# Tile-shape order, norm products and weight-load order in the local attention of a fused two-layer block

**Trace summary.** How to read it: one execution, slowest core, us unless ns; L and a number is a source line. 1 busy time by engine, 2 the same in 40 slices (tenths; PEclk the granted TensorE clock), 3 DMA queues, 4 the chain that set the end, 5 groups by cost and what they waited for, 6 DMA issues and landing times.

```text
span 204.8 us, 3980 instructions; the slowest of 8 cores (201.2 to 204.8 us)
## 1 busy us (share of the span) xinstructions
PE 187.7 (92%) x1392; PEld 119.4 (58%) x1392; DVE 142.5 (70%) x406; ACT 126.5 (62%) x294; POOL 60.5 (30%) x70
## 2 busy tenths in 40 slices
PE   6999999995989999999999988999998999997871
PEld 2585655664667766665555766856784544363440
DVE  2593997786247885989757655544566379999992
ACT  3247253489291297685449889465876684974681
POOL 2019341044060000234433264600000003778920
PEclk9999999997999999999999999999999999999997
DMA  6944239992000000212321100000000000000001
GB/s 121 300 175 178 102 79 243 297 306 60 0 3 3 3 0 3 104 51 104 111 96 32 26 3 2 3 0 3 0 0 0 0 0 0 3 5 0 0 0 51
DMA packets 5155, 12.65 MB, mean 62 GB/s; under 512 B 880, under 2 KB 1424, under 8 KB 4880
## 3 DMA queue, kind: packets, MB, share of 16 engines
q1 hardware_dynamic: 5136, 12.41, 20.0%
HBM read 6.87 MB, written 0.26 MB: 35 GB/s over the span
## 4 chain that ended last, share of the span: by engine, by line
PE 72%; DVE 14%; issue 5%; ACT 4%; POOL 3%; DMA 2%; SPq 0%; DVEq 0%; ACTq 0%; POOLq 0%
PE banks L531 6%; PE banks L618 5%; PE banks L451 4%; PE banks L432 4%; PE banks L695 4%; PE banks L591 4%; PE banks L710 3%; PE banks L811 3%; PE banks L671 3%; PE banks L548 3%; PE banks L473 3%; PE banks L516 3%; PE banks L474 3%; PE banks L563 2%; DVE heads L1551 2%
## 5 line engine op out<-in xcount | busy, mean ns | idle before, releaser
L1608 POOL TENSOR_TENSOR QK<-QK,swapped 128x512 f32<-128x512 f32 x16 | 20.2, 1270 | 56.1 <-DMA swapped<-sines 56.0
L1010 ACT ACTIVATE MS<-MS,fnm 128x128 f32<-128x128 f32 x64 | 24.9, 390 | 4.8 <-DVE fnm L1289 4.8
L1634 POOL TENSOR_TENSOR MS<-MS,frs 128x512 f32<-128x512 f32 x16 | 16.5, 1039 | 36.0 <-DVE frs L1295 35.9
L1289 DVE CUSTOM_DVE_ANT_0 MS<-banks,W,qn 128x128 f32<-128x128 f32 x64 | 18.3, 346 | 10.0 <-PE banks L531 10.0
L976 ACT ACTIVATE squares<-banks 128x512 f32<-128x512 f32 x16 | 9.6, 598 | 19.4 <-DVE sines L1258 19.4
L1372 DVE TENSOR_REDUCE nmax<-banks 128x4 f32<-128x1024 f32 x16 | 18.8, 1219 | 2.1 <-PE banks L671 2.0
L1077 ACT ACTIVATE PT<-banks 128x1024 f32<-128x1024 f32 x16 | 15.5, 1024 | 4.9 <-PE banks L695 4.9
L1021 ACT ACTIVATE PP<-banks 128x512 f32<-128x512 f32 x16 | 9.4, 589 | 11.5 <-PE banks L548 11.2
L1257 DVE TENSOR_TENSOR QK<-banks,rope 128x512 f32<-128x512 f32 x16 | 11.0, 687 | 6.6 <-PE banks L474 5.5
L1644 POOL TENSOR_TENSOR QK<-W,dt 128x512 f32<-128x512 f32 x3 | 3.1, 1047 | 39.3 <-ACT dt L1121 39.3
L451 PE MATMUL banks<-W 128*128 128x256 f32 x48 | 14.2, 418 | 0.4 <-DVE W L1209 0.4
(11 more groups left out here) (221 smaller groups left out, 422.6 us busy)
## 6 DMA issues: line engine op xcount, KB each, us to landing
swapped<-sines SPq DMA_DIRECT2D x32, 128.0 KB, 2.1
W<-w SPq DMA_DIRECT2D x1, 1562.0 KB, 18.3
W<-w SPq DMA_DIRECT2D x1, 1561.5 KB, 11.7
V<-V SPq DMA_DIRECT2D x8, 128.0 KB, 7.7
W<-w SPq DMA_DIRECT2D x1, 793.5 KB, 6.5
W<-w SPq DMA_DIRECT2D x1, 642.5 KB, 10.2
W<-w SPq DMA_DIRECT2D x1, 544.0 KB, 9.1
W<-w SPq DMA_DIRECT2D x2, 256.0 KB, 6.6
```

Source lines behind the costliest of these rows:

```text
L1010: m = A(P, P, ACT.Exp, scale=-1.0, bias=pair_rows(fnm, b, s)[:, i:i + 1], accum_out=pair_rows(fsum, b, s)[:, i:i + 1])
L1289: dve.tensor_tensor_reduce(pair(MS, b, s)[:, c], t[:, a:a + 128], wt("band")[:, i % 2 * 128:i % 2 * 128 + 128], qn[:, 2 * b + i % 2, h:h + ...
L1608: gp.tensor_tensor(QK[:, p, :, tokens(b)], QK[:, p, :, tokens(b)], swapped[:, b, k % NSIN, :, :], ALU.add)\
L1634: gp.tensor_tensor(P, P, pair_rows(frs, b, s - 1).unsqueeze(2).to_broadcast([128, 4, 128]), ALU.mult)\
```

**Starting point.**

- profiled execution, its time: 206.61 us
- span of its slowest core (all cores): 204.8 us (201.2 to 204.8)
- mean granted clock, the eight cores: 0.996 0.997 1.0 0.985 0.996 0.986 0.994 0.996
- their spans, us: 203.4 203.1 201.2 204.8 202.9 204.6 203.9 201.3
- TensorE busy: 187.7 us (92%)
- VectorE, ScalarE, GpSimd busy: 142.5, 126.5, 60.5 us
- chain that ended last: PE 72%, DVE 14%, issue 5%, ACT 4%, POOL 3%, DMA 2%
- `swapped<-sines` transfers, issue to landing: 2.1 us median, x32 of 128 KB

**Reference program.**

```python
xn = _layernorm(x)
s  = latent_attention(xn)                 # 16 heads of width 8
g  = silu(local_attention_stack(xn))      # two layers of _layer
x  = x + s * g
...                                       # then a Mamba2 block gated by an 8-expert layer

def _layer(x, ...):
    h = shift_token(x)
    q, k, v = split(h @ wqkv)             # 8 heads x 64
    q, k = l2norm(q) * qs, l2norm(k) * ksc
    q, k = rotary_xpos(q, k)
    # per window of 64 queries: keys of the window before and of its own
    sim  = einsum('bhwid,bhwjd->bhwij', q * 8, look_around(k))
    attn = softmax(where(mask, -max, sim))
    o    = einsum('bhwij,bhwjd->bhwid', attn, look_around(v))
    x = x + o @ wo
    ...                                   # layer norm, gated GELU MLP, residual
```

**Change tried.** The sums of squares of a pair's queries and keys are taken in one product of 512 columns into 32 partitions of its own, where the keys' part had been 4 products of 256 columns accumulated in pairs into two groups. The scores' tiles of 64 by 128 of both pairs come first and those of 64 by 64 after them. The products with values of pairs 0 and 1 are issued together at step 4 and those of 2 and 3 at step 6, ahead of the step's transposes, where they had been issued one pair at a step (3 to 6) behind the transposes. The four late weight loads are issued on SyncE's queue behind the copies of the values of sequence 0, layer 0, where they had been issued at the first norms of sequence 1.

```diff
@@ PE, f_norms
                     for p in range(FP):
-                        mm(t[QN_ROWS * p:QN_ROWS * p + QN_ROWS, 0:SEQ], wt("heads0"), squares[:, b, p, 0, :],
-                           start=True, stop=True)
-                    for j in range(2):
-                        for g in range(2):
-                            m = mm(t[QN_ROWS * g:QN_ROWS * g + QN_ROWS, SEQ:], wt(f"heads{j}"),
-                                   squares[:, b, 2 * g + j, 1, :], start=(j == 0), stop=(j == 1))
+                        m = mm(t[QN_ROWS * p:QN_ROWS * p + QN_ROWS, :], wt("heads"),
+                               squares[:, b, p, :, :].rearrange("p i t -> p (i t)"), start=True, stop=True)
@@
-                        rows = slice(QN_ROWS * g, QN_ROWS * g + QN_ROWS)
+                        rows = slice(64 * g, 64 * g + 64)
@@ PE, f_scores
                 for j in range(2):
                     each(slice(0, 128), slice(0, 128), slice(0, 128), slice(0, 128), j)
-
+                for j in range(2):
                     each(slice(0, 64), slice(128, 192), slice(64, 192), slice(128, 256), j)
                     each(slice(64, 128), slice(192, 256), slice(128, 256), slice(128, 256), j)
@@ PE, f_att
                 if s < FP and s % 2 == 0:
                     f_scores(l, b, s // 2)
+                if s == 4:
+                    pe.wait_ge(S["f_v", b], (l + 1) * 2)
+                    pe.wait_ge(S["f_v2", b], (l + 1) * 2 * 16)
+                if 4 <= s and s % 2 == 0:
+                    f_pv(l, b, s - 4)
+                    f_pv(l, b, s - 3)
                 if 2 <= s < FP + 2:
                     f_transposes(l, b, s - 2)
-                if s == 3:
-                    pe.wait_ge(S["f_v", b], (l + 1) * 2)
-                    pe.wait_ge(S["f_v2", b], (l + 1) * 2 * 16)
-                if 3 <= s:
-                    f_pv(l, b, s - 3)
@@ ScalarE, f_norms
-                    K = norms[0:2 * QN_ROWS, b, SEQ:]
+                    K = norms[:, b, SEQ:]
@@ VectorE, f_att
-                if 3 <= s:
-                    dve.wait_ge(*bank_filled(("f_o", l, b, s - 3)))
-                    t = bank_to_read(("f_o", l, b, s - 3))
-                    dve.tensor_copy(OT[:, b, s - 3, :], t[:, 0:SEQ]).then_inc(S["f_oT", b], 1)
+                if 4 <= s and s % 2 == 0:
+                    for i in (s - 4, s - 3):
+                        dve.wait_ge(*bank_filled(("f_o", l, b, i)))
+                        t = bank_to_read(("f_o", l, b, i))
+                        dve.tensor_copy(OT[:, b, i, :], t[:, 0:SEQ]).then_inc(S["f_oT", b], 1)
@@ SyncE, f_v (the issue of the four late loads, out of f_norms)
-            def f_norms(l, b, part):
-
-                if l == 0 and part == 0 and b == 1:
+                if l == 0 and b == 0:
                     for i in range(5, len(spans)):
                         load(i)
@@ host_layout
-        put(f"pick{j}", (r[:, None] % QN_ROWS == 2 * j + r[None, :] // 64) * -1.0)
-        put(f"heads{j}", (2 * j + r[:, None] // 64 == np.arange(QN_ROWS)[None, :]) * 1.0)
+        put(f"pick{j}", (r[:, None] % 64 == QN_ROWS * j + r[None, :] // 64) * -1.0)
+    put("heads", (r[:, None] // 64 == np.arange(QN_ROWS)[None, :]) * 1.0)
```

More of the change, by code:

```diff
@@ L76, in layout @@
         [(f"fqk0_{p}", 256) for p in range(2, FP)],
-        [("pick0", 128), ("pick1", 128), ("heads0", QN_ROWS), ("heads1", QN_ROWS), ("fv0", INNER), ("band", SW)],
+        [("pick0", 128), ("pick1", 128), ("heads", QN_ROWS), ("fv0", INNER), ("band", SW)],
         [("wl", 128), ("wq", PLANES * 128), ("wk", PLANES * 128), ("wv", 128), ("bq", PLANES), ("bl", 1)],
@@ L986, in f_norms @@
                     act.wait_ge(S["k_rnorm", b], 2 * l + 1)
-                    A(K, K, ACT.Exp, scale=-0.5, bias=HALF_SHIFT[0:2 * QN_ROWS, :]).then_inc(S["k_rnorm", b], 1)
+                    A(K, K, ACT.Exp, scale=-0.5, bias=HALF_SHIFT).then_inc(S["k_rnorm", b], 1)
                     return
@@ L1721, in _ @@
             steps = {
-                "f_proj": f_proj, "f_norms": f_norms, "f_v": f_v, "a_maxT": a_maxT, "c_end": c_end,
+                "f_proj": f_proj, "f_v": f_v, "a_maxT": a_maxT, "c_end": c_end,
             }
```

**Estimate beforehand.** TensorE was taken to bound the kernel, busy 92% of the span. Savings of 1.8 + 2.4 + 1.7 + 3.7 = 9.6 us, with a good quarter expected back, gave 199.4 us as likeliest, range 196.5 to 203.0.

**Effect.** The edit saved 3.7% of the run time.

The changed kernel took 198.02 us (median of 4 runs, 197.88 to 198.1) against 206.06 us (median of 4, 204.69 to 208.28, one run more than in the section above): ratio 0.963, 95% interval 0.958 to 0.968. The profiled execution took 198.09 us.

The account below looks back on a forecast made before the run.

Parts of the forecast that it names:

- Norm products, 1.8 us: Queries' and keys' norm products on TensorE: 1.42 us falls to about 1.0 us, four times 0.45 gives 1.8 us.
- A change of tile shape costs 0.15 us, so the scores gain 2.4 us: Score calls on TensorE: each has four shape changes and keeps two; 8 calls times 0.30 are 2.4 us.
- Paired value products, 1.7 us: Products with values: pairing drops two groups of four per layer and sequence; 16 times 0.15 are 2.4, say 1.7 us.
- The stall, 2.2 us, and the half clock behind it, 1.5 us: Before TensorE's first product with values: 2.22 us waiting for V2's copy, then halved clock costing 1.2 and 0.3; 3.7 us.
- Only on the slowest cores: Limit on the 3.7 us of stall and halved clock: only the slowest cores have it; fastest span 3.6 us shorter.
- The load order as the part that takes the stall away: Loads: V2's copy sits behind 4.1 MB of weights, 7.7 us to landing against 2.1 for swapped copies; 3.7 us saved.
- A good quarter back: Discount on the 9.6 us: VectorE and GpSimd hold 17% of the chain, and pairing removes a transposition between copy and product.
- The way to the other side: Paired value products wait for ScalarE's copy, its next for VectorE's evictions: eight 1.5 us stalls, 209 us; chance of slower 0.03.

**Why the prediction was right, and where its parts were not.**

The forecast was 199.4 us, faster by over 2%, with 196.5 to 203.0 as the range; the kernel took 198.02 us against 206.06 us. The main cause of the outcome has two parts. TensorE's own work between the first norm product and the state-space stage got shorter by 5.97 us, of which about 4.5 us reached the end (132.44 us for that stretch in the kernel before with only the loads moved, 127.99 us in the changed kernel). And a stall of TensorE ahead of its first product with values went away: the product waited for the copy of the values into `V2`, which was queued behind 4.1 MB of weights. Together with the lower clock that followed it on two cores, the stall had cost 0.9 us on the best core and 4.5 us on the worst (133.33 and 136.96 us against 132.44 us), and 4.2 us on the core that ended last. The slowest core sets the time, so it had both.

The first part is shown by putting each change of TensorE's work back alone, the cause of the stall by moving the loads alone. How much of the 8.0 us the stall made is less firmly known. The rest beside 4.45 us is 3.6 us, near the 4.2 us of the stretches, but on another chip the loads alone took only 1.05 us off the median (205.58 against 206.63 us).

- **Norm products, 1.8 us.** Right. Four products of 512 columns side by side take 1.00 us in place of 1.42; with them put back alone TensorE was busy 1.96 us more and the stretch grew by 1.77 us. About 0.2 us of the 1.96 are not theirs: score products right behind the widened products with `pick` no longer change the tile shape (1.21 us a call in place of 1.31).
- **A change of tile shape costs 0.15 us, so the scores gain 2.4 us.** Right in kind, a little low in size. An order with two changes in a call took 1.51 us, between 1.67 us for the old order with three and 1.31 us for the new one with one, so a change costs 0.16 to 0.20 us there. With the old order put back alone TensorE was busy 2.85 us more, and the stretch grew by 2.25 us. The Trainium skill, TensorEngine Tiling (Array Packing), Key Properties, says that a change of the tiling mode, not just of the tile, drains TensorE. The traces agree, with 0.16 to 0.20 us a change inside these calls.
- **Paired value products, 1.7 us.** Mis-sized. With one pair at a step alone put back TensorE was busy 1.16 us more and the stretch 0.54 us longer. The forecast had counted about eleven changes at 0.15 us. Pairing made 14 separate blocks of value products into 8, so twelve sides went, but the far side of a block costs 0.10 us (the same filler products took 1.99 us behind value products and 1.89 us behind transposes), and where a block had stood between two unlike shapes one change must stay, which is argued here and was not counted. The other 0.6 us came back as waits, 0.73 us for VectorE's copies out of the paired banks and 0.16 us for another of its results, less 0.31 us by which the waits for GpSimd got shorter.
- **The stall, 2.2 us, and the half clock behind it, 1.5 us.** The cause was read rightly: with the loads alone moved no core stood still. The forecast gave the copy 7.7 us, the median of eight; the ones that TensorE waited for took 15.4 to 18.0 us, and 2.3 us with the loads moved, and on every core the product started within 0.2 us of the later one's landing. The Trainium skill, DMA: Bandwidth & Descriptors, Queues, rings and completion order, says that each DMA engine takes descriptors of a queue in ring order, and these landing times agree with that. The size of 3.7 us was a little low: 4.2 us for the core that ended last and 4.5 us for the worst. "Only on the slowest cores" was wrong for the stall, which all eight had (0.61 to 2.88 us); only the half clock was confined, to cores 3 and 5.
- **The load order as the part that takes the stall away.** Half right. With the loads back in their old place and all else changed there was no stall either, and the stretch was 127.99 us, as in the changed kernel: pairing puts the first product with values behind four more filler products, a score call and a set of transposes, and there the late copy had landed 0.2 to 2.8 us before it. One cost stood in the sum once, and two parts of the change each remove it. Here this did no harm to the sum; had the two been forecast one by one, it would have been counted twice.
- **"A good quarter back", 2.5 of 9.6 us.** Too much. On the worst core the stretch shrank by 136.96 - 127.99 = 8.97 us of the 9.6. Of TensorE's 5.97 us, 1.4 us came back as waits (0.60 for the scores, 0.19 for the norms, 0.62 for the pairs), and of the stall nothing was seen to come back. The medians fell by 8.0 us, where the forecast had 7.0. This too large discount is the larger part of its distance of 1.4 us; the other 0.4 us is that the forecast started from 206.45 us, the median of three runs, and the fourth brought it to 206.06.
- **The way to the other side, eight stalls of 1.5 us from pairing.** It did not come. No value product waited for ScalarE's copy, the waits for VectorE's copies were 0.73 us in all, and no clock fell.

That the sum came so close is partly luck. For TensorE's work it had 1.8 + 2.4 + 1.7 = 5.9 us, and 1.96 + 2.85 + 1.16 = 5.97 us were measured: what the scores gave over the forecast made up for what the pairs gave less.

**What to carry to other kernels.**

Where TensorE's queue is the limit, read the price of a change of tile shape off two equal groups, one behind another shape and one behind itself, and sort products by shape before looking for less work. Take the price as a guide: it was 0.15 us so read, and 0.10 to 0.20 us in the runs. Count the product's consumers too, as grouping also groups their waits. A small copy that gates TensorE goes on the queue ahead of bulk loads that nobody reads yet, and its landing time is read for that copy, not as a median over all of its kind (17.8 against 7.7 us here). When cores that run the same program differ by 2%, look for one wait of unequal length. What it costs the slowest core, here 4.2 us with a wait of 2.2 us in it, is about what a fix can earn, and on a chip where other cores end last it can earn less.

**What the runs showed of the hardware that was not expected.**

The longest stall did not cost the clock. Core 0 stood still for 2.88 us and kept 1.00; cores 3 and 5 stood still for 2.22 and 2.55 us and fell to half, the 1.2 GHz level, for about 3 us. The busy times by window of the kernel before, cores 0 and 3, from 50 to 52 us (clock third from the end; core 5 has 0.50 there too):

```profile
50.00:52.00 2.00, 2.00 (x10) 1.51 (x12) 0.42 (x1) 0.78 (x5) 0.00 (x0) 1.00 0.00 0
...
50.00:52.00 2.00, 2.00 (x7) 1.62 (x6) 0.42 (x1) 1.13 (x6) 0.13 (x1) 0.50 0.00 0
```

Chips differ under the same work. With TensorE busy without a gap, cores 4 to 7 of both chips of the experiments had a clock of 0.81 in the window from 20 to 30 us, the other four 0.98 to 1.00, and on the chip of the first measurement all had 1.00 there. In the window from 10 to 20 us all eight cores of both chips had 0.89 to 0.94, where the first had 1.00. In the changed kernel with the loads put back, cores 5 and 0:

```profile
20.00:30.00 10.00, 10.00 (x55) 5.83 (x53) 7.45 (x12) 2.85 (x6) 3.26 (x3) 0.81 0.14 54
...
20.00:30.00 10.00, 10.00 (x60) 5.69 (x58) 9.16 (x14) 3.88 (x8) 3.40 (x3) 1.00 0.21 79
```

That moved the median of one kernel by 2.4 us (200.42 us with the loads put back, where the stretch equals that of the kernel of 198.02 us), as much as the parts under test. The kernel before moved less, from 206.06 us to 206.63 us on the same chip and 207.65 us on the other, so a ratio does not carry over unchanged either. Why the clocks differ was not tried.
